# Attention with a convolution: q and k held as scaled f16 halves instead of f32r halves

**Trace summary.** The page is one execution under the profiler, slowest core; times in us unless marked ns, Lnnn a source line. Parts: engine busy times, 40 slices in busy tenths (PEclk is TensorE's granted clock), DMA queues, the critical chain, the costliest instruction groups (busy, mean ns, idle before and its releaser), DMA issues.

```text
span 450.7 us, 10375 instructions; the slowest of 8 cores (445.8 to 450.7 us)
## 1 busy us (share of the span) xinstructions
PE 429.8 (95%) x3313; PEld 342.8 (76%) x3313; DVE 368.3 (82%) x606; ACT 323.0 (72%) x617; POOL 59.7 (13%) x57
## 2 busy tenths in 40 slices
PE   1799899999999999999999999999999999999994
PEld 0577667888888788888888788878788888878783
DVE  4588868996899799988998789978998799876555
ACT  3587578888767677767766776767776776678882
POOL 2647960120000010001000000001000100000000
PEclk9999969999999999999999999999999999999999
DMA  7420100000000010002000200001000200020201
GB/s 193 156 68 0 37 0 1 3 1 0 2 2 1 19 55 1 1 1 73 1 0 1 68 7 1 0 20 55 1 1 2 71 1 1 2 64 11 69 2 37
DMA packets 7762, 11.65 MB, mean 26 GB/s; under 512 B 1884, under 2 KB 2782, under 8 KB 7710
## 3 DMA queue, kind: packets, MB, share of 16 engines
q1 hardware_dynamic: 7422, 10.68, 8.3%
q10 hardware_dynamic: 288, 0.30, 0.3%
HBM read 7.81 MB, written 3.15 MB: 24 GB/s over the span
## 4 chain that ended last, share of the span: by engine, by line
PE 92%; DVE 2%; issue 2%; DMA 2%; ACT 0%; DVEq 0%; SPq 0%; ACTq 0%
PE acc_bank L468 29%; PE m_bank L387 13%; PE s_bank L442 13%; PE s_bank L448 13%; PE s_bank L443 13%; DMA w_in<-w_parts 1%; PE s_bank L416 1%; PE s_bank L411 1%; PE s_bank L403 1%; PE s_bank L400 1%; PE s_bank L405 1%; DMA k_hi<-neg_shifted 1%; PE y_bank L502 1%; PE y_bank L515 1%; PE y_bank L514 1%
## 5 line engine op out<-in xcount | busy, mean ns | idle before, releaser
L652 ACT ACTIVATE p_hi<-s_bank 128x512 f16<-128x512 f32 x255 | 151.5, 594 | 98.9 <-PE s_bank L448 98.1
L813 DVE TENSOR_TENSOR p_lo<-s_bank,p_hi 128x512 f16<-128x512 f32 x255 | 175.2, 687 | 51.7 <-ACT s_bank L653 49.6
L727 DVE TENSOR_REDUCE part_max<-m_bank 128x1 f32<-128x512 f32 x246 | 165.3, 684 | 12.2 <-PE m_bank L387 10.8
L653 ACT ACTIVATE s_bank<-s_bank 128x512 f32<-128x512 f32 x255 | 152.1, 596 | 0.0
L468 PE MATMUL acc_bank<-v_ops,p_hi 128*128 128x193 f16 x1024 | 146.7, 248 | 0.0
L468 PE MATMUL acc_bank<-v_ops,p_lo 128*128 128x97 f16 x1024 | 141.8, 209 | 0.1
L468 PEld LDWEIGHTS acc_bank<-v_ops,p_lo 128*128 128x128 f16 x1024 | 95.9, 98 | 31.7 <-issue 31.6
L442 PE MATMUL s_bank<-k_lo,q_hi 96*128 96x512 f32 x255 | 108.6, 426 | 1.1 <-DVE p_lo L813 1.1
L468 PEld LDWEIGHTS acc_bank<-v_ops,p_hi 128*128 128x128 f16 x1024 | 100.9, 99 | 2.5 <-issue 2.4
L387 PE MATMUL m_bank<-q_hi,k_max 96*128 96x512 f32 x246 | 101.9, 414 | 0.5 <-DVE part_max L727 0.5
L448 PE MATMUL s_bank<-k_hi,q_hi 97*128 97x512 f32 x255 | 102.0, 400 | 0.4 <-DMA k_hi<-neg_shifted 0.4
(11 more groups left out here) (127 smaller groups left out, 252.0 us busy)
## 6 DMA issues: line engine op xcount, KB each, us to landing
x_stage<-x_parts SPq DMA_DIRECT2D x16, 256.0 KB, 6.3
y_sb<-x SPq DMA_DIRECT2D x8, 384.0 KB, 3.6
y<-y_sb SPq DMA_DIRECT2D x14, 192.0 KB, 2.1
y<-y_sb SPq DMA_DIRECT2D x4, 96.0 KB, 2.2
w_in<-w_parts ACTq DMA_DIRECT2D x2, 144.0 KB, 5.2
k_hi<-neg_shifted SPq DMA_DIRECT2D x8, 2.0 KB, 1.9
wd_in<-wd SPq DMA_DIRECT2D x1, 72.8 KB
ident<-identity SPq DMA_DIRECT2D x1, 64.0 KB, 6.2
```

Source lines behind the costliest of these rows:

```text
L652: nc.scalar.activation(p_hi[:, g % P_RING, :], s, ACT.Exp, scale=SCALE)
L653: nc.scalar.activation(s, s, ACT.Exp, scale=SCALE).then_inc(p_done, 1)
L727: nc.vector.tensor_reduce(part_max[:, kt, qb:qb + 1], bank[:, :], axis=AX.X, op=ALU.max)\
L813: nc.vector.tensor_tensor(p_lo[:, g % P_RING, :], s_bank[g % S_RING][:, :], p_hi[:, g % P_RING, :], ALU.subtract).then_inc(p_lo_done, 1)
```

**Old kernel.**

| what | value |
|---|---|
| time, median of 3 runs | 451.35 us (451.19 to 451.58) |
| the profiled execution: span of the slowest core | 450.7 us (cores 445.8 to 450.7) |
| TensorE busy | 429.8 us (95%) |
| VectorE busy | 368.3 us (82%) |
| ScalarE busy | 323.0 us (72%) |
| GpSimd busy | 59.7 us (13%) |
| chain that ended last | PE 92%, DVE 2%, DMA 2%, issue 2% |
| moved in the first four slices of 11.3 us | 193, 156, 68, 0 GB/s |

**Task.**

```python
# x: (8, 192, 64, 64) f32; Wt: (288, 192); Wd: (192, 96); N = 64*64 = 4096 pixels; LATENT = 96
t = einsum('bchw,oc->bohw', x, Wt) + bt
Q, V, K = t[:, :96], t[:, 96:192], t[:, 192:]          # each reshaped to (B, 96, N)
score = einsum('bcq,bck->bqk', Q, K) / sqrt(96)
index = softmax(score, axis=1)                          # over the queries, for each key
out = einsum('bcq,bqk->bck', V, index)
out = einsum('bchw,oc->bohw', out, Wd) + bd
return out + x
```

**Patch.** q and k are stored as f16 high and low halves, multiplied by a power of two. The power comes from a bound, found on chip: the largest element of all of x times the largest weight times 192, plus the largest bias; it is spread to all partitions by a transpose, a reduction and a product with ones. Until it is known, v's eight tiles and the first five tiles of k and q are made and held. The scale of the exponential undoes the powers, and the constant shift is its bias. Minus the maximum goes in as two f16 rows beside k. The maximum product's weights are read from the high half of k with a stride of four elements, not from a copy. V is scaled where it leaves the transpose's bank. All of x stays in SBUF, so its loads wait for nothing. The subtraction for x's second part moves from GpSimd to VectorE.

```diff
-        q_hi = sb("q_hi", [L + 1, N], F32R)
-        q_lo = sb("q_lo", [L, N], F32R)
-        k_hi = sb("k_hi", [L + 1, N], F32R)
-        k_lo = sb("k_lo", [L, N], F32R)
-        k_max = sb("k_max", [L, 2, KT, P], F32R)
+        q_hi = sb("q_hi", [LS, N], F16)
+        q_lo = sb("q_lo", [L, N], F16)
+        k_hi = sb("k_hi", [LS, N], F16)
+        k_lo = sb("k_lo", [L, N], F16)
...
+    QK = [(name[0], int(name[1:])) for name in "k0 q0 q1 q2 q3 q4 q5 q6 q7 k1 k2 k3 k4 k5 k6 k7".split()]
+    HELD = 5
+    FIRST_TILES = "v0 k0 v1 q0 v2 v3 q1 v4 v5 q2 v6 v7 q3".split()
...
             def max_product(c, n):
-                nc.tensor.matmul(ring[n % len(ring)][:, :], k_max[:, c % 2, kt, :], q_hi[0:L, cols(qb)],
-                                 start=True, stop=True).then_inc(max_made, 1)
+                if c == 0 and n < M_RING:
+                    pe.wait_ge(v_out, CHUNKS - M_RING + n + 1)
+                if c >= 1 or n >= M_RING:
+                    pe.wait_ge(max_taken, MAXES * c + n - M_RING + 1)
+                k = k_hi[0:L, cols(c)].rearrange("l (p t) -> l t p", t=KT)
+                nc.tensor.matmul(m_bank[n % M_RING][:, :], k[:, kt, :], q_hi[0:L, cols(qb)],
+                                 start=True, stop=True).then_inc(max_made, 1)
...
+            def spread_stats():
+                pe.wait_ge(ident_in, 16)
+                pe.wait_ge(columns_set, 2)
+                pe.wait_ge(v_out, CHUNKS - M_RING)
+                pe.wait_ge(stat_done, 4)
+                nc.tensor.transpose(y_bank[:, 0:P], stats[:, :], ident[:, :]).then_inc(stat_turned, 1)
+                pe.wait_ge(scale_step, 2)
+                nc.tensor.matmul(y_bank[:, P:P + 4], ones[:, :], stat_diag[:, :], start=True, stop=True)\
+                    .then_inc(stat_spread, 1)
...
-            for u in range(TILES):
-                make_tile(u)
-                for n in FIRST_BEHIND[u]:
-                    max_product(0, n)
+            for name in FIRST_TILES:
+                make_tile(name[0], int(name[1:]))
+            spread_stats()
+            for step, (kind, i) in enumerate(QK[HELD:]):
+                make_tile(kind, i)
+                if step < CHUNKS:
+                    for n in range(KT * step, KT * (step + 1)):
+                        max_product(0, n)
+                if step in V_TURN_EARLY:
+                    turn_v(V_TURN_EARLY[step])
...
+            def x_maximum(j):
+                for part in range(2):
+                    dve.wait_ge(x_in[part][j], 16)
+                nc.vector.tensor_reduce(x_part_max[:, j:j + 1], x_stage[:, j, :, :], axis=AX.XY, op=ALU.max,
+                                        apply_absolute_value=True).then_inc(x_max_done, 1)
...
+            def find_scales():
+                dve.wait_ge(x_max_done, CHUNKS)
+                nc.vector.tensor_reduce(stats[:, 0:1], x_part_max[:, :], axis=AX.X, op=ALU.max).then_inc(stat_done, 1)
+                dve.wait_ge(stat_turned, 1)
+                nc.vector.tensor_reduce(stat_max[:, :], y_bank[:, 0:P], axis=AX.X, op=ALU.max).then_inc(scale_step, 1)
...
+            find_scales()
+            held_lo(0)
+            held_lo(1)
+            for qb in range(CHUNKS):
+                for n in range(KT * qb, KT * (qb + 1)):
+                    take_max(0, n)
+                if qb + 2 < HELD:
+                    held_lo(qb + 2)
+            join_max(0)
+            split_max(0)
...
-                nc.scalar.activation(p_hi[:, g % P_RING, :], s, ACT.Exp, scale=SCALE)
-                nc.scalar.activation(s, s, ACT.Exp, scale=SCALE).then_inc(p_done, 1)
+                scale = s_scale[:, 0:1]
+                nc.scalar.activation(p_hi[:, g % P_RING, :], s, ACT.Exp, bias=P_SHIFT, scale=scale)
+                nc.scalar.activation(s, s, ACT.Exp, bias=P_SHIFT, scale=scale).then_inc(p_done, 1)
...
-                    if t == QT // 4 and c + 2 < CHUNKS:
-                        act.wait_ge(max_made, MAXES * (c + 1))
-                        copy_k(c + 2)
```

More of the change, by code:

```diff
@@ L53, in attention_conv_kernel @@
     P_SCALE_LOG = 10
-    P_SHIFT = P_SCALE_LOG * float(np.log(2.0)) / SCALE
+    P_SHIFT = P_SCALE_LOG * float(np.log(2.0))
+    QK_TOP_LOG = 11
     V_TOP_LOG = 14
-    V_LEAST = 2.0 ** -100
+    ROW_LOG = 15
+    LS = L + 2
+    LEAST = 2.0 ** -40
     EXPONENT_BITS = 0x7F800000
+    KINDS = "qvk"
     S_RING = 3
@@ L61, in attention_conv_kernel @@
     P_RING = 5
-    X_RING = 4
-    STAGES = 4
     LAG = 2
[L68 to L78, removed]
-    for u in range(TILES):
[L80 to L90, removed]
+    QK = [(name[0], int(name[1:])) for name in "k0 q0 q1 q2 q3 q4 q5 q6 q7 k1 k2 k3 k4 k5 k6 k7".split()]
+    HELD = 5
+    FIRST_TILES = "v0 k0 v1 q0 v2 v3 q1 v4 v5 q2 v6 v7 q3".split()
+    V_TURN_EARLY = {2: 0, 4: 1, 6: 2}
+    EARLY_V = len(V_TURN_EARLY)
     V_TURN_AT = {KT * i - 3: i for i in range(EARLY_V, CHUNKS)}
@@ L187, in attention_conv_kernel @@
         w_lo_done = sem("w_lo_done")
-        x_in = [[sem(f"x_in{part}_{i}") for i in range(STAGES)] for part in range(2)]
+        x_in = [[sem(f"x_in{part}_{j}") for j in range(CHUNKS)] for part in range(2)]
         x_hi_done = sem("x_hi_done")
-        x_lo_done = sem("x_lo_done")
+        xa_lo_done = sem("xa_lo_done")
+        xb_lo_done = sem("xb_lo_done")
+        x_max_done = sem("x_max_done")
+        bound_part = sem("bound_part")
+        stat_done = sem("stat_done")
+        stat_turned = sem("stat_turned")
+        stat_spread = sem("stat_spread")
+        scale_step = sem("scale_step")
+        v_made = sem("v_made")
+        v_out = sem("v_out")
         tile_made = sem("tile_made")
         tile_hi_done = sem("tile_hi_done")
-        tile_done = sem("tile_done")
+        tile_lo_done = sem("tile_lo_done")
         tile_copied = sem("tile_copied")
         copy_lo_done = sem("copy_lo_done")
-        v_stat = sem("v_stat")
-        v_scaled = sem("v_scaled")
-        v_scaled_late = sem("v_scaled_late")
         v_turned = sem("v_turned")
@@ L241, in attention_conv_kernel @@
         end_done = sem("end_done")
-        def max_banks(c):
-            return m_bank if c >= 1 else first_m_bank
+        HALVES_KNOWN = 7
+        S_SCALE_KNOWN = 8
+        V_POWER_KNOWN = 9
         def half_cols(a):
@@ L254, in cols, with wait_tile_free, wait_qk @@
             return slice(j * CHUNK, (j + 1) * CHUNK)
[L256 to L265, removed]
-            else:
-                eng.wait_ge(tile_done, sum(tile not in COPIED for tile in ORDER[:u + 1]))
-        def tiles_through(i):
-            return max(ORDER.index((kind, i)) for kind in "qvk") + 1
+        def wait_tile_free(eng, u):
+            if u < HELD:
+                eng.wait_ge(tile_lo_done, u + 1)
+            else:
+                eng.wait_ge(tile_copied, u - HELD + 1)
+        def wait_qk(eng, kind, i):
+            u = QK.index((kind, i))
+            if u < HELD:
+                eng.wait_ge(tile_lo_done, u + 1)
+            else:
+                eng.wait_ge(copy_lo_done, u - HELD + 1)
         block = ctx.enter_context(nc.Block())
@@ L277, in load_x, with move_max_rows @@
             def load_x(j):
-                stage = j % STAGES
-                if j >= STAGES:
-                    sp.wait_ge(x_lo_done, 2 * (j - STAGES + 1))
                 for part in range(2):
[L282 to L287, removed]
+                    sp.dma_start(x_stage[:, j, part, :], x_parts[:, part, cols(j)]).then_inc(x_in[part][j], 16)
+            def move_max_rows(c):
+                sp.wait_ge(max_rows_done, 2 * c + 2)
+                for r in range(2):
+                    row = k_hi[L + r:L + r + 1, cols(c)].rearrange("o (p t) -> o p t", t=KT)
+                    sp.dma_start(row, max_rows[:, r, :]).then_inc(max_row_in, 16)
             def load_x_res(c):
@@ L327, in _ @@
             for j in range(CHUNKS):
[L328 to L333, removed]
@@ L334, in _, with copy_lo @@
-            pool.wait_ge(columns_set, 2)
-            for kind, i in COPY_LO_ORDER:
-                n = copy_number(kind, i)
+                pool.wait_ge(x_hi_done, 2 * j + 1)
+                nc.gpsimd.tensor_tensor(x_lo[:, j, 0, :], x_stage[:, j, 0, :], x_hi[:, j, 0, :], ALU.subtract)\
+                    .then_inc(xa_lo_done, 1)
+            def copy_lo(u):
+                kind, i = QK[u]
+                n = u - HELD
                 hi, lo = (q_hi, q_lo) if kind == "q" else (k_hi, k_lo)
-                pool.wait_ge(tile_copied, n)
-                nc.gpsimd.tensor_tensor(lo[:, cols(i)], copied[:, n - 1, :], hi[0:L, cols(i)], ALU.subtract)\
+                pool.wait_ge(tile_copied, n + 1)
+                nc.gpsimd.tensor_tensor(lo[:, cols(i)], copied[:, n % 3, :], hi[0:L, cols(i)], ALU.subtract)\
@@ L340, in _, with copied_v_lo @@
                     .then_inc(copy_lo_done, 1)
+            def copied_v_lo(i):
+                tiles = slice(i * KT, (i + 1) * KT)
+                pool.wait_ge(v_copy_done, i + 1)
```

(158 more changed lines are left out.)

243 lines of the change are left out of this document (89 added, 154 removed).

**Predicted.** TensorE was taken to limit the chunks, VectorE close behind. From 451 us, 18 us came off the steady part and 6 us were added for a longer head: 439 us, 8 in 10 between 426 and 455 us.

**After the run.** New time over old: 1.0144, so slower.

The kernel after takes 457.81 us (median; 457.12 to 458.0) against 451.29 us: the ratio is 1.0144, with a 95% interval of 1.0129 to 1.0159. It is 6.5 us slower. The prediction was 439 us, in a range of 426 to 455 us. In some executions of these kernels a die ran at a lower granted clock and took some per cent longer; the ratios leave these executions out.

A forecast was written before the change was run, and what follows sets the result against it.

The forecast's parts named there:

- the gain of the f16 products: Chunks: f16 products 0.215 us apart instead of 0.23, plus hidden weight loads, less VectorE's limit: 18 us off the steady part.
- the forecast's 15 us: Chunks: 992 f16 products, each 0.015 us shorter, take away 15 us.
- Its other term: Chunks: the exposed f32r load behind a wait, 0.07 us about once in each of 112 pairs, gives 6 us at most.
- the prediction's rival: Products keep 0.23 us pitch because VectorE or the strided load holds them; head 8 us longer; 459 us; slower overall 0.20.
- the start is 6 us longer: Head, up to the first full score: it comes at 62 us instead of 55.72, 6 us later.
- three steps: Head: halves possible at about 34 us, then 25 us of VectorE work, then 3 us of transfer; first full score 62 us.
- The first: Head: all of x lands at about 26 us; thirteen tiles and a chain of small operations are through at about 34 us.
- the second: Head: VectorE does 32 maxima and five low halves, 37 times 0.69 us, in 25 us.
- the end: Head: the transfer of the maxima's rows takes 3 us before the first full score.
- the next limit: Chunks: VectorE stands close behind TensorE, so at most some 4 us a chunk can be won before it binds.

**Why the prediction was wrong.**

The kernel became 1.4% slower because two new costs, a start that is 16.8 us longer and exponentials that take 6.9 us more in the chunks, outweighed a gain of 16.8 us that was forecast nearly right. Three measured times give the account. With the f16 halves alone in the kernel before (scales written as numbers) it took 434.6 us, 16.8 us less than before. The kernel after with its exponentials' scale as a number took 449.0 us: the new start, and what came with it, cost 14.4 us. The kernel after itself takes 457.8 us: 8.8 us more with the scale read from a tensor. So 451.4 - 16.8 + 14.4 + 8.8 = 457.8. Of the 8.8 us, 6.9 lie in the chunks and are the exponentials' own; the other 2 lie in the start and are within its spread from core to core.

**Right: the gain of the f16 products.** The prediction took 18 us off the chunks, from products 0.215 us apart in place of 0.23, with VectorE close behind TensorE. Measured: 0.217 us, and 16.3 us less between the first and the last full score (383.0 to 366.7 us) with the f16 halves alone. In the mean of the products in a row (90 to 400 us) the distance fell from 0.233 to 0.217 us, which is the forecast's 15 us for 992 products. Its other term, up to 6 us for a weight load that shows behind a wait, was not measured apart (its own factors, 0.07 us in 112 pairs, give 7.8). The strided weight load, which the prediction's rival blamed, shows no cost: with the scale as a number the kernel after, which reads k in place, took 365.3 us for the same stretch.

**Wrong: the start is 6 us longer.** It is 16.8 us longer: the first full score came at 72.3 us, not at 62. The forecast had three steps: halves from 34 us on, then 25 us for 37 operations of VectorE back to back, then 3 us for the transfer of the maxima's rows. The first came out, in part by luck: the first low half began at 33.80 us, but x had landed by 22.5 us and not at 26, and the tiles and small operations behind it took 11 us and not 8. The step that failed was the second: from the first low half to the last maximum VectorE took 33.9 us (33.80 to 67.72 us), 8.9 of the 10.3 us that the start missed by; the end took 4.6 us and not 3. VectorE's own time was sized right: with the scales set at the start and the maximum products between a tile's products, the same operations took 26.1 us. But in the kernel after they did not stand back to back:

- TensorE makes a whole tile, five products, and then four maximum products, and two banks hold only two of them. VectorE waited 9.7 us for maximum products behind 34 us. With these products put between those of the tile it waited 2.6 us, the first full score came at 65.5 us, and the kernel took 451.8 us. TensorE's clock also came back earlier in this run, so not all of this gain is the order's.
- TensorE stood nearly idle for 5 us while the scales were found, and its granted clock fell to half, so that the first steps took 4.7 us and not 3.4. With 17 useless products in that wait the mean clock stayed at 1.00 from 30 to 70 us, the first full score came at 69.2 us, and the kernel took 453.7 us.
- The last three tiles were still to be copied by ScalarE when VectorE had done. The chain of waits ends in these copies (at 71.84 us) and not in the maxima's transfer as forecast, but that ended only 0.6 us earlier.

What the whole growth of the start consists of is told better by the medians of the eight cores than by a single core. The first full score came at 54.4 us before and at 70.2 us after; at 62.5 us with the scales simply set at the start, at 64.2 us with the other order of the products, and at 58.0 us with both. So of the 15.8 us the finding of the scales (the wait for all of x, VectorE's reductions over it, the small operations and the lost clock) costs 7.7 us, or 6.2 if the order is mended first, and the order that the wait had forced on the work costs 6.0 us, or 4.5 if the scales are known first. The two weigh about the same; what the remaining 3.6 us are stays open.

**Missing: the exponentials.** The prediction kept ScalarE's work as it was and named only VectorE as the next limit. The scale went from a number to a tensor of one element for each partition, and the two exponentials of a tile went from 594 and 596 ns to 690 and 663 ns. With the number put back they took 595 and 598 ns, the stretch from the first to the last full score fell from 372.2 to 365.3 us, and the kernel took 449.0 us. This ate 6.9 us of the chunks' gain, and that is why the chunks showed 10.8 us and not 16 or 18. The last chunk shows the limit outright: its 64 exponentials, 0.57 to 0.60 us from start to start, fill some 37 of its 37.7 us, and in a stretch of 10 us ScalarE (the fourth pair) is busy 9.81:

```profile
430.00:440.00 10.00, 9.98 (x92) 6.29 (x90) 5.91 (x9) 9.81 (x18) 0.00 (x0) 1.00 0.14 41
```

In the other chunks ScalarE is busy some 84% (293.74 of 350 us from 80 to 430 us) and costs time all the same, 0.8 us a chunk. The timeline shows by which wait:

```profile
203.18 0.69 DVE L835 TENSOR_TENSOR p_lo<-s_bank,p_hi 128x512 f16<-128x512 f32 x1 [0.37 <-ACT s_bank L652]
204.28 0.38 PE L453 MATMUL s_bank<-k_hi,q_hi 98*128 98x512 f16 x1
204.62 0.38 PE L379 MATMUL m_bank<-q_hi,k_hi 96*128 96x512 f16 x1
```

VectorE's low half waits for the second exponential, the reduction behind it ends later (at 204.47 us), and only then has the next maximum product a bank: it starts 0.34 us behind the full score and not 0.217. From 90 to 400 us 34 of the 170 maximum products behind a full score are as late as that, which is some 4 us of the 5 that the chunks lost there; with the scale as a number the mean distance is 0.219 us again.

The Trainium skill had this price: "ScalarE: Activation LUTs", section "What ACT_TABLE_LOAD costs", says that each operand given as a pointer to one value for each partition adds about 93 ns to an activation. The trace agrees for the first exponential, 95 ns more, and shows 65 to 67 ns for the one that follows it.

The rival named in the prediction, 459 us, came close to the time by luck: it let the f16 products keep the old distance, which they did not, and had the start 8 us longer, half of what it became. It did not name the exponentials.

**What to carry to other kernels.**

A value that depends on all of the input, put ahead of work that used to run among the loads, costs more than its own chain: it orders the work behind it, and the wait can cost TensorE its clock. Budget such a start by the alternation of the engines (which bank is free when), not by the busiest engine's sum. And an operand that turns from a number into a tensor is a change of every instruction that reads it: multiply it by their count before calling them unchanged; here 510 exponentials, each 65 to 95 ns longer, took back 6.9 us of the 16.3 that the f16 halves win in the chunks.

**What the runs showed of the hardware.**

- An exponential over 128 x 512 from PSUM with its scale from a tensor took 690 ns (writing f16) or 663 ns (writing f32), with a number 595 or 598 ns. With a number as scale, a bias other than zero changed nothing (596 ns, and 594 without).
- Products of 512 columns start 0.217 us apart with f16 operands, 0.23 us with f32r, at the full clock. A weight load of f16 with a stride of four elements took 113 ns and 98 ns without, and the products kept their distance.
- A wait of TensorE of 5 us, broken only by a transpose and a small product, was followed by half clock; with 17 useless products in the wait it was not.
